# A diagonal operand laid out step by step instead of in pairs of steps

### What is the reference?

```
e  = stack([tbl_f[ids[:, f]] for f in range(26)], axis=1)      # 512 x 26 x 32
x1 = einsum('bik,bjk,hij->bhk', e,  e, W1) + b1                # 512 x 128 x 32
x2 = einsum('bik,bjk,hij->bhk', x1, e, W2) + b2
z  = sum(concat([x1, x2], axis=1), axis=-1)                    # 512 x 256
h  = relu(concat([z, dense_ctx]) @ W_top1 + b_top1)
y  = relu(h @ W_top2 + b_top2) @ W_top3
```

### What was edited?

The diagonal's two steps are no longer interleaved: the step becomes a plain dimension outside the fields, and the four group columns of a field are the innermost dimension. A matmul's moving operand is then one contiguous run of 108 or 44 elements instead of every second element. ScalarE's copies walk the steps outside and the fields inside, so that they read `emb_t` with a stride of 32 elements and write with a stride of 4. The memsets that put the ones into the last row are four instead of eight. The products, and so the stationary operand, stay as they were.

```diff
-        diag = sb("diag", [P, 2, SQ // 2, F + 1, NG, 2])
+        diag = sb("diag", [P, 2, SQ, F + 1, NG])
...
             def moving(q, t, l0):
-                return diag[:, q % 2, t // 2, l0:, :, t % 2].rearrange("p l g -> p (l g)")
+                return diag[:, q % 2, t, l0:].rearrange("p l g -> p (l g)")
...
-                    last = nc.scalar.activation(diag[rows, q % 2, :, l0:l0 + n, g].rearrange("p t f b -> p f t b"),
-                                                fields(rows), ACT.Copy)
+                    last = nc.scalar.activation(diag[rows, q % 2, :, l0:l0 + n, g],
+                                                emb_t[rows, q % 2, SLOT[c]:SLOT[c] + n].rearrange("p f t -> p t f"), ACT.Copy)
...
-                for i in range(2):
-                    nc.vector.memset(diag[g * SQ:(g + 1) * SQ, i, :, F, g], 1.0)
+                nc.vector.memset(diag[g * SQ:(g + 1) * SQ, :, :, F, g], 1.0)
```

### Where does the old version spend its time?

The page is one execution under the profiler, slowest core; times in us unless marked ns, Lnnn a source line. Parts: engine busy times, 40 slices in busy tenths (PEclk is TensorE's granted clock), DMA queues, the critical chain, the costliest instruction groups (busy, mean ns, idle before and its releaser), DMA issues.

```text
span 154.3 us, 3887 instructions
## 1 busy us (share of the span) xinstructions
PE 129.4 (84%) x1598; PEld 114.3 (74%) x1598; DVE 87.3 (57%) x246; ACT 83.0 (54%) x192; POOL 86.0 (56%) x92
## 2 busy tenths in 40 slices
PE   0069994900799897999999998999999999999993
PEld 0036662600799676988999897799989999989991
DVE  0689619999999799999918640980846000000000
ACT  3117760699355356896354897127479835460031
POOL 6777777777887877787777787777720000000000
PEclk9999999996599999999999999999999999999999
DMA  4985455920000411000000411000040000031000
GB/s 99 310 216 149 121 103 113 274 70 17 17 9 16 112 23 19 15 13 17 13 17 13 112 27 19 17 13 17 13 108 13 6 6 0 4 84 25 11 0 1
DMA packets 10169, 8.61 MB, mean 56 GB/s; under 512 B 3165, under 2 KB 8967, under 8 KB 10152
## 3 DMA queue, kind: packets, MB, share of 16 engines
q1 hardware_dynamic: 7464, 6.99, 16.7%
q0 software_dynamic: 2688, 1.38, 6.2%
HBM read 6.59 MB, written 0.00 MB: 43 GB/s over the span
## 4 chain that ended last, share of the span: by engine, by line
PE 65%; SPq 12%; ACT 9%; DMA 8%; DVE 2%; issue 2%
PE bank L351 17%; PE bank L372 12%; PE bank L335 10%; DMA ids_row<-in_ids_of 7%; PE bank L296 6%; SPq L239 5%; PE bank L420 4%; ACT diag L519 4%; SPq L257 3%; PE bank L309 3%; ACT wgt L570 3%; PE bank L375 2%; PE bank L396 2%; PE bank L397 2%; PE bank L398 2%
## 5 line engine op out<-in xcount | busy, mean ns | idle before, releaser
L276 POOL DMA_INDIRECT emb<-in_tbl,idx x84 | 84.4, 1005 | 26.0 <-issue 25.3
L372 PE MATMUL bank<-sums,wgt 128*128 128x128 f32 x208 | 24.3, 277 | 1.1 <-ACT wgt L570 0.8
L372 PEld LDWEIGHTS bank<-sums,wgt 128*128 128x128 f32 x208 | 23.5, 192 | 2.3 <-ACT sums L466 1.2
L466 ACT ACTIVATE sums<-bank 128x432 f32<-128x432 f32 x32 | 17.0, 532 | 15.1 <-PE bank L351 15.1
L309 PE MATMUL bank<-w_pairs,sums 128*128 128x352 f32 x52 | 17.3, 493 | 9.1 <-DMA sums<-in_w_t 9.1
L519 ACT ACTIVATE diag<-emb_t 32x256 f32<-32x256 f32 (+1 forms) x48 | 23.9, 498 | 0.4
L351 PE MATMUL bank<-diag,prod 128*64 128x108 f32 x256 | 16.2, 278 | 8.3 <-ACT diag L519 8.3
L309 PEld LDWEIGHTS bank<-w_pairs,sums 128*128 128x128 f32 x52 | 10.6, 206 | 15.0 <-issue 10.3
L351 PEld LDWEIGHTS bank<-diag,prod 128*64 128x64 f32 x256 | 14.1, 148 | 9.5 <-issue 9.3
L543 ACT ACTIVATE v_or_prod<-bank 128x352 f32<-128x352 f32 x26 | 12.0, 463 | 14.5 <-PE bank L309 11.7
L776 DVE TENSOR_SCALAR h_sb<-bank,cols_sb 128x128 f32<-128x128 f32 x1 | 0.3, 349 | 32.8 <-PE bank L428 32.8
(11 more groups left out here) (83 smaller groups left out, 172.8 us busy)
## 6 DMA issues: line engine op xcount, KB each, us to landing
sums<-in_w_t SPq DMA_DIRECT2D x2, 832.0 KB, 7.1
emb<-in_tbl,idx POOLq DMA_INDIRECT x84, 2.7
sums<-sums_raw SPq DMA_DIRECT2D x8, 160.0 KB
ids_row<-in_ids_of SPq DMA_DIRECT2D x4, 312.5 KB
wt<-in_W_top SPq DMA_DIRECT2D x2, 512.0 KB, 7.4
gram<-sums_raw SPq DMA_DIRECT2D x40, 8.0 KB
table_sb<-in_tbl SPq DMA_DIRECT2D x3, 125.0 KB
w_sb<-in_w SPq DMA_DIRECT2D x1, 338.0 KB, 3.4
```

Source lines behind the costliest of these rows:

```text
L276: nc.gpsimd.indirect_dma_start(out=emb[:, q, f * K:(f + 1) * K], out_offset=None, in_=tables[ORDER[f]], in_offset=bass.IndirectOffsetOnAxi ...
L372: nc.tensor.matmul(z2_bank[:, 0:P], wgt1[:, l, :], sums1[:, l, :], start=(l == 0), stop=False)
L466: nc.scalar.activation(sums1[:, :, n * G1 * NG:(n + 1) * G1 * NG].rearrange("p l (t g) -> p l t g", g=NG), sum1_banks[n % 3][:, 0:G1 * W1] ...
```

### How fast was the old version?

| engine | busy us | share of the span |
|---|---|---|
| TensorE matmul | 129.4 | 84% |
| VectorE | 87.3 | 57% |
| ScalarE | 83.0 | 54% |
| GpSimd | 86.0 | 56% |

### Did it help?

Run time went up by 4.4%.

The changed kernel takes 163.77 us against 156.81 us before (medians of ten runs each); the ratio is 1.0438, with a 95% interval of 1.0383 to 1.0492. The change is slower by about 4.4%. The profiled execution took 163.05 us with a span of 161.5 us, 7.2 us more than the span of before.

What follows compares the result with a forecast made beforehand. The prediction took the hand-over of the diagonal from ScalarE to TensorE as the bound: +2.0, +1.4, 0 and +1.7 us in the four batches, 5.1 us on 157.5, gave 162.6 us, range 157 to 166.

Steps and rivals of the forecast that it cites:

- the copies lie on the path in batches one, two and four, and not in the third: ScalarE-to-TensorE hand-over: longer copies delay batches one, two, four by 2.0, 1.4, 1.7 us; third has 3.5 us slack, adds 0.
- a copy gains 0.154 us (256 elements) and 0.192 us (320): ScalarE's diagonal copies: 0.6 ns more an element; eight and four copies make 2.0 us a batch.
- the pairs of before already paid a part of the penalty: ScalarE's copies before: adjacent pairs already cost part of a 0.8 ns an element penalty, so 0.6 ns was taken.
- reading and writing scattered elements makes the copy slow: ScalarE's diagonal copies: reads 128 bytes apart and writes 16 bytes apart, none adjacent, add 0.6 ns an element.
- the contiguous operand gives TensorE little: TensorE's list-one matmuls: 32 in 1.72 us are already 0.50 ns a column at half width; little left to gain.

### Why was the prediction right, and where a size was off?

The kernel became slower by 4.4% because ScalarE's copies into the diagonal became longer: from 476 to 669 ns for 256 elements and from 542 to 791 ns for 320. In three of four batches TensorE has to wait for the last of them before it can start list one, the matmuls of 108 columns that read the diagonal. The proof is in both directions. With the layout of before, and only the order in which the copies walk it exchanged, the kernel took 164.74 us, as slow as the change. With the changed layout, and copies shortened to 478 and 550 ns by laying fewer steps, it took 156.2 us and was 0.996 of before (0.9905 to 1.0014).

- *That the copies lie on the path in batches one, two and four, and not in the third.* Right. The start of list one moved by 2.62, 2.09, 0.14 and 1.96 us in the four batches; 2.0, 1.4, 0 and 1.7 us were predicted. In the third, TensorE waits for the stores into `gram` both before and after (the last landed at 94.63 and 99.49 us), and the diagonal is done before list one can start.
- *That a copy gains 0.154 us (256 elements) and 0.192 us (320).* The direction was right, the size too small: 0.193 and 0.249 us, which is 0.75 and 0.78 ns an element instead of 0.6. Eight and four copies make 2.5 us a batch instead of 2.0. This term was mis-sized, and it carries most of the difference between the 5.1 us summed up and the 7.0 us measured (163.77 less 156.81). That the forecast of 162.6 us came within 1.2 us of the result is in part luck: it started from 157.5 us, the median of three executions, 0.7 us above the median of ten.
- *That the pairs of before already paid a part of the penalty, and that only the rest is added.* Right as a mechanism. Copies that read and write a run of the same length took 409 ns, so pairs paid 67 ns and single elements pay 260 ns, which is 1.0 ns an element (260 by 256). The value was taken from VectorE's reduction over elements 128 bytes apart (0.8 ns more than its straight pass) and then cut down for the pairs; ScalarE's own full penalty was larger than VectorE's, so the rest after the pairs came to about that 0.8. That a figure from two different VectorE operations lay so near was luck.
- *That reading and writing scattered elements makes the copy slow.* Right, but either one is enough. With the write scattered and the read straight the 256-element copy took 660 ns, the other way round 644 ns, with both scattered 669 ns. The Trainium skill's page "Advanced Engine Details and Errata", section "SBUF Cachelines", states lines of 16 bytes, a penalty when each access falls in another line, and that at least two accesses in a line are needed to hide the latency. The runs agree with the first two: with a straight read, single elements written 16 or 432 bytes apart cost nearly the same (660 and 668 ns). On the third, the adjacent pairs that the kernel before wrote took most of the penalty away but not all, with 476 ns against 409 ns for a run; whether the rest comes from the lines or from a walk in rows of two, no run separates.
- *That the contiguous operand gives TensorE little.* Right. Sixteen list-one matmuls take 0.76 instead of 0.82 us. In the third batch the two lists that read the diagonal took 15.06 us (103.16 to 118.22) instead of 15.47 us (98.31 to 113.78). This 0.4 us had no term in the sum; it brought ScalarE to the fourth batch's copies that much sooner, and is one reason why 2.5 us of longer copies moved the fourth start by 1.96 us only. In the first batch nothing was gained: the lists took 12.09 us (42.14 to 54.23) instead of 11.87 us (39.52 to 51.39). There list one's first 32 matmuls took 3.15 us at a granted clock of 0.50 both times, and the 32 of list two behind them took 1.58 us at a mean of 0.58, so mostly still at the 1.2 GHz level, against 1.08 us at 0.91 before.
- *The end.* The sum had no term behind the fourth start, and 0.4 us was lost there. TensorE's matmuls on `gram` followed the work ahead of them without a wait before (146.70 us); after the change they start only when the last store into it has landed (153.60 us). The ten store issues ahead of them stretched from 6.71 to 7.86 us in the profiled run, the first of them 2.18 us long; no run shows why. It need not come with the new layout: in the kernel with this layout that reads straight and writes single elements 432 bytes apart the ten took 7.16 us, the matmuls on `gram` did not wait, and from the fourth start to the end it was 31.4 us (162.1 less 130.66), less than the 31.8 us of before. The end of the chain after the change:

```profile
144.60 2.18 SPq L257
...
151.87 1.73 DMA gram<-sums_raw
153.65 0.49 PE bank L382 x2
```

### What carries over to other kernels?

A layout that makes one engine's operand contiguous can make another's copy scattered; price the copy by its elements, since in these kernels a single scattered element cost ScalarE about 1 ns more than one in a run, on the read or on the write, and scattering the second side too cost hardly more (660 or 644 ns with one side scattered, 669 ns with both, 409 ns with none). A straight read did not rescue a scattered write, so turning the loops of such a copy round was not a way out. Before spending ScalarE's time on TensorE's operand, look at how long each finished operand stands ready: 0.6 and 0.3 us of slack turned most of a 2.5 us growth into waiting.

### What did the runs show of the hardware that was not expected?

- Four copies into the four quarters of the partitions followed each other without overlap: four of 409 ns took 1.67 us with runs, four of 476 ns took 1.94 us with pairs. The 128-partition operations ahead of them did overlap: in the kernel before, one of 410 ns began 0.31 us after the other (31.63 and 31.94 us). No run shows the cause.
- In some kernels the granted clock fell after TensorE's second long wait. In the kernel whose copies read straight and write single elements 16 bytes apart, TensorE waited 1.6 us for the diagonal of the last batch, and the granted clock then fell from 1.00 to a mean of 0.52, so to about the 1.2 GHz level, in the window from 130 to 133 us; list one's first 32 matmuls took 3.06 us. In the profile of the change it stayed at 1.00 after a wait of 2.3 us, and the same 32 took 1.70 us, so the length of the wait alone does not decide it. The chain of the kernel with the straight read:

```profile
129.96 3.06 PE bank L351 x32
133.02 1.22 PE bank L335 x32
```

With the clock at full the two took 1.70 and 0.94 us in the change, so the fall cost 1.6 us in that execution (3.06 + 1.22 less 1.70 and 0.94). The kernel whose copies read single elements and write a run shows the same fall (0.57 from 128 to 131 us). The loss of the change does not rest on it, since the profile of the change has the loss without the fall.
